# Two fused transformer layers: the stage between them is split between the end of the first and the start of the second

## The diff under test

The middle block goes away. Silu, product, sum and LayerNorm of tiles 0-3 move into layer 0's draining steps, each stage of a tile one slot after the other, with their four transposes as "N" pieces on TensorE; x, s and layer 1's first three weight units are loaded in layer 0, and those units split there. Silu of tiles 4-7 stays in layer 0; their product, sum, LayerNorm and transposes stand among layer 1's first projections and in its first slot. Layer 1's loads have a new order, and |W| and sign(W) of the binary weights move from VectorE to ScalarE. Layer 0's q/k tiles get addresses that layer 1's weights share. Cut to its core:

```diff
+NORM_TURNS = ((NS + 1, 2), (NS + 2, 0), (NS + 2, 1), (NS + 2, 2))
...
+            if at in NORM_TURNS:
+                put_other(at, ("N", NORM_TURNS.index(at), 0, 0))
...
+        added_at = {t: s * 3 + p for s in range(NS, NS + 3) for p in range(3) for kind, g, t in done[s][p]
+                    if kind == "D" and g == NI // GI - 1}
+        assert sorted(added_at) == list(range(NT))
+        at_plus = lambda n, upto: {q: [t for t in range(upto) if added_at[t] + n == q] for q in range(3 * NS, 3 * NS + 12)}
+        SWISH, WEIGH, STATS, NORM = at_plus(1, NT), at_plus(2, 4), at_plus(3, 4), at_plus(4, 4)
...
+                    for t in WEIGH.get(3 * s + p, ()):
+                        sp.wait_ge(summed1, t + 1)
+                        sp.dma_start(d["x1"][t * P:(t + 1) * P, :], x_in[:, t, :]).then_inc(x1_stored, 16)
+                if s == NS - 4:
+                    sp.wait_ge(s_done, NS - 4)
+                    for u in range(3):
+                        sp.dma_start(pre_raw[:, u, :], d["w1"][0, u, :, :]).then_inc(pre_loaded[u], 16)
+                if s == NS - 1:
+                    sp.wait_ge(gp_full, full_no["U", NI - 1, 1])
+                    sp.dma_start(x_in[:, :, :], d["x"][0:HALF, :].rearrange("(t p) n -> p t n", p=P)).then_inc(in_loaded[0], 16)
+                    sp.wait_ge(s_stored, 16 * 2 * SK)
+                    for b in range(2):
+                        sp.dma_start(s_in[:, b * SK:(b + 1) * SK, :], d["s0"][b, :, :, :]).then_inc(in_loaded[1 + b], 16)
+            sp.wait_ge(x1_stored, 16 * 4)
...
+            def turn_norm(t):
+                out = bank(("N", t, 0))
+                pe.wait_ge(ln1.normed, t + 1)
+                ln1.pe_turn_into(pe, t, out).then_inc(ln1.turned, 1)
...
+            def swish1(t):
+                act.wait_ge(added, NT * (NI // GI - 1) + t + 1)
+                act.activation(facc[:, t, :], facc[:, t, :], ACT.Silu).then_inc(swished1, 1)
+
+            def pre_hi(u):
+                act.wait_ge(pre_loaded[u], 16)
+                act.wait_ge(s_done, NS - 4)
+                act.copy(w1_h[:, u, :], pre_raw[:, u, :]).then_inc(c_w_hi, 1)
...
+                if (b, j) == (B - 1, 1):
+                    dve.wait_ge(deq_lo, len(JOBS))
+                elif SK * b + j >= 1:
                     dve.wait_ge(s_stored, 16 * (SK * b + j))
-                dve.tensor_copy(s_out[:, :], held(use)).then_inc(s_copied, 1)
+                dve.tensor_copy((s_last if (b, j) == (B - 1, 1) else s_out)[:, :], held(use)).then_inc(s_copied, 1)
+
+            def weigh1(t):
+                dve.wait_ge(swished1, t + 1)
+                dve.wait_ge(in_loaded[1 + t // SK], 16)
+                dve.tensor_tensor(facc[:, t, :], facc[:, t, :], s_in[:, t, :], ALU.mult).then_inc(weighed1, 1)
...
+                        elif kind == "N":
+                            ln1.dve_lo(dve, a)
+                    for t in NORM.get(3 * s + p, ()):
+                        if t == 0:
+                            dve.wait_ge(deq_lo, len(JOBS))
+                        ln1.dve_norm(dve, t)
+                    for t in STATS.get(3 * s + p, ()):
+                        dve.wait_ge(summed1, t + 1)
+                        ln1.dve_stats(dve, t)
+                    for t in WEIGH.get(3 * s + p, ()):
+                        weigh1(t)
...
-def combine_and_normalise(nc, sem, d, xnT_h, xnT_l, ident, mhalf, facc):
-
-    with ExitStack() as ctx:
...
+                    for t in WEIGH.get(3 * s + p, ()):
+                        pool.wait_ge(weighed1, t + 1)
+                        pool.wait_ge(in_loaded[0], 16)
+                        pool.tensor_tensor(x_in[:, t, :], x_in[:, t, :], facc[:, t, :], ALU.add).then_inc(summed1, 1)
+                    for t in STATS.get(3 * s + p, ()):
+                        ln1.pool_rstd(pool, t)
+                    if s == NS - 1:
+                        pool.wait_ge(deq_lo, len(JOBS))
+                        pool.wait_ge(c_w_hi, p + 1)
+                        pool.tensor_tensor(w1_l[:, p, :], pre_raw[:, p, :], w1_h[:, p, :].bitcast(F32),
+                                           ALU.subtract).then_inc(c_w_lo, 1)
...
+        ORDER[0, 0] = [("tv", 0), ("q", 0, 2), ("ln", 2), ("q", 0, 3), "turn01", ("f", 2), "turn2", ("ln", 3), ("f", 3), "pv", None]
+        FIRST = [("k", 0), ("q", 0, 0), ("q", 0, 1), ("alpha",), ("v", 0), ("ln", 0), ("f", 0), ("f", 1), ("ln", 1)]
...
+            for dst, src in ((cos, d["cos"]), (sin, d["sin"])):
                 sp.dma_start(dst[:, :], src).then_inc(const_loaded, 16)
+            sp.dma_start(causal[:, :], d["causal"]).then_inc(causal_loaded, 16)
+            sp.wait_ge(s_stored, 16 * 3 * SK)
+            sp.dma_start(gate[:, 4:4 + SK, :], d["s0"][2, :, :, :]).then_inc(s4_loaded[0], 16)
+            sp.dma_start(x4[:, :, :], d["x"][HALF:T, :].rearrange("(t p) n -> p t n", p=P)).then_inc(x4_loaded, 16)
+            load(3)
             for k in range(KT):
                 sp.dma_start(bin_w[:, k, :], d["w_bin"][k * P:(k + 1) * P, :]).then_inc(bin_loaded[k], 16)
-            load(2)
-            load(3)
+            sp.wait_ge(s_stored, 16 * 4 * SK)
+            sp.dma_start(gate[:, 4 + SK:4 + 2 * SK, :], d["s0"][3, :, :, :]).then_inc(s4_loaded[1], 16)
+            load(4)
             sp.dma_start(bias[:, :], d["bias"].partition_broadcast(P)).then_inc(bias_loaded, 16)
-            for n in range(4, len(LOADS)):
+            load(5)
+            for i in range(4):
+                sp.wait_ge(summed4, i + 1)
+                sp.dma_start(d["x1"][(4 + i) * P:(5 + i) * P, :], x4[:, i, :]).then_inc(x1_stored, 16)
+            for n in range(6, len(LOADS)):
                 load(n)
...
+                if J == 1:
+                    pe.wait_ge(ln.lo, 4)
...
-            for u in range(3):
-                split((0, u))
             rope_hi(("k", 0))
+            split((0, U_V))
+            for k in range(KT):
+                act.wait_ge(bin_loaded[k], 16)
+                act.activation(size[:, k, :], bin_w[:, k, :], ACT.Abs).then_inc(sized, 1)
+            rope_hi(("q", 0, 0))
+            for k in range(KT):
+                act.activation(sign[:, k, :], bin_w[:, k, :], ACT.Sign).then_inc(signed, 1)
+            rope_hi(("q", 0, 1))
             gp_in(act, ("alpha",))
             act.mul(alpha[:, :], held(("alpha",)), 1.0 / D).then_inc(alpha_set, 1)
-            split((0, U_V))
-            rope_hi(("q", 0, 0))
-            rope_hi(("q", 0, 1))
+            value_copy(0)
+            ln.act_hi(act, 0)
             split((0, 4))
             split((0, 5))
+            ln.act_hi(act, 1)
...
+            def weigh(i):
+                dve.wait_ge(s4_loaded[i // SK], 16)
+                dve.tensor_tensor(acc[:, 4 + i, :], acc[:, 4 + i, :], gate[:, 4 + i, :], ALU.mult).then_inc(weighed4, 1)
+
+            def stats(i):
+                dve.wait_ge(summed4, i + 1)
+                ln.dve_stats(dve, i)
+
+            dve.wait_ge(const_loaded, 32)
             rope(("k", 0))
-            for k in range(KT):
-                dve.tensor_scalar(below[:, k, :], bin_w[:, k, :], 0.0, None, ALU.is_lt).then_inc(less, 1)
-                dve.wait_ge(less, k + 1)
-                dve.scalar_tensor_tensor(sign[:, k, :], bin_w[:, k, :], 0.0, below[:, k, :], ALU.is_gt, ALU.subtract).then_inc(signed, 1)
-                if k % 2:
-                    rope(("q", 0, k // 2))
+            weigh(0)
+            weigh(1)
+            rope(("q", 0, 0))
+            stats(0)
+            rope(("q", 0, 1))
+            ln.dve_norm(dve, 0)
+            weigh(2)
+            stats(1)
+            weigh(3)
+            ln.dve_norm(dve, 1)
+            stats(2)
             dve.wait_ge(alpha_set, 1)
+            ln.dve_lo(dve, 0)
             add(("f", 0))
+            ln.dve_norm(dve, 2)
             add(("f", 1))
+            stats(3)
+            ln.dve_lo(dve, 1)
+            ln.dve_norm(dve, 3)
+            dve.wait_ge(causal_loaded, 16)
...
+            def join(i):
+                pool.wait_ge(weighed4, i + 1)
+                pool.wait_ge(x4_loaded, 16)
+                pool.tensor_tensor(x4[:, i, :], x4[:, i, :], acc[:, 4 + i, :], ALU.add).then_inc(summed4, 1)
...
-        layer0(nc, sem, d, xnT_h, xnT_l, ident, mhalf, sums)
-        combine_and_normalise(nc, sem, d, xnT_h, xnT_l, ident, mhalf, sums)
-        layer1(nc, sem, d, xnT_h, xnT_l, ident, sums)
+        shared = [sem(n) for n in ("s_stored", "x1_stored", "c_w_hi", "c_w_lo")]
+        late_at, w1_h, w1_l = layer0(nc, sem, d, xnT_h, xnT_l, ident, mhalf, early_at, sums, shared)
+        layer1(nc, sem, d, xnT_h, xnT_l, ident, mhalf, early_at, late_at, w1_h, w1_l, sums, shared)
```

More of the change, by code:

```diff
@@ L95, in __init__ @@
             sem(f"ln{tag}_{n}") for n in ("stats", "moments", "shifted", "rstd", "normed", "turned", "hi", "lo"))
-        (self.x_of, self.st, self.mv, self.ve, self.rs, self.mhalf, self.xn, self.ps,
-         self.xnT_h, self.xnT_l, self.ident) = bufs
```

(126 more changed lines are left out.)

126 lines of the change are left out of this document (40 added, 86 removed).

## What the kernel has to compute

```python
x  = hidden_states                       # 4 x 256 x 512, that is 8 tiles of 128 tokens
xn = layernorm(x)
s  = L0_attention(xn)                    # 32 heads of 16, clipped qkv, q/k LayerNorm, ALiBi, causal
g  = silu(L0_ffn(xn))                    # gate/up/down with dequantized int4 weights, 512 -> 1792 -> 512
x  = x + s * g                           # between the layers ...
xn = layernorm(x)                        # ... and this
s  = L1_attention(xn)                    # 32 query heads, 8 key/value heads of 128, rotary, causal
g  = silu(xn @ (mean|W| * sign(W)).T + bias)
return x + s * g
```

## Baseline

| | |
|---|---|
| median of 3 runs | 1214.88 us (1213.05 to 1216.36) |
| profiled execution, time / span | 1217.24 / 1215.0 us |
| TensorE (PE) busy | 1126.3 us, 93% |
| VectorE (DVE) busy | 856.0 us, 70% |
| ScalarE (ACT) busy | 562.9 us, 46% |
| GpSimd (POOL) busy | 579.9 us, 48% |

### One profiled run, no edit

How to read it: one execution, slowest core, us unless ns; L and a number is a source line. 1 busy time by engine, 2 the same in 40 slices (tenths; PEclk the granted TensorE clock), 3 DMA queues, 4 the chain that set the end, 5 groups by cost and what they waited for, 6 DMA issues and landing times.

```text
span 1215.0 us, 19756 instructions
## 1 busy us (share of the span) xinstructions
PE 1126.3 (93%) x6680; PEld 922.1 (76%) x6680; DVE 856.0 (70%) x2383; ACT 562.9 (46%) x1413; POOL 579.9 (48%) x433
## 2 busy tenths in 40 slices
PE   7997899998999999269999999999999999999998
PEld 5785677876877877147788888788888888888886
DVE  7976676666667675666777677767676767676777
ACT  4435545454455452215544545445535454454343
POOL 5766755353546330444734543626436336355241
PEclk9999899999999999679999999999999999999999
DMA  7266554635444320530110300201102002011021
GB/s 261 86 197 194 166 174 118 186 88 139 144 135 139 106 70 1 207 128 18 53 36 1 87 1 19 70 1 53 35 1 81 8 18 70 2 44 44 1 88 70
DMA packets 47587, 101.37 MB, mean 83 GB/s; under 512 B 6016, under 2 KB 14848, under 8 KB 47488
## 3 DMA queue, kind: packets, MB, share of 16 engines
q1 hardware_dynamic: 47488, 100.11, 27.2%
HBM read 85.40 MB, written 14.68 MB: 82 GB/s over the span
## 4 chain that ended last, share of the span: by engine, by line
PE 33%; DVE 9%; ACT 6%; POOL 4%; issue 3%; DMA 2%; SPq 0%; DVEq 0%; ACTq 0%; POOLq 0%
PE c_gp L144 8%; PE c_gp L146 7%; PE c_gp L145 7%; ACT c_pr L1443 5%; DVE c_cross L1539 3%; PE c_gp L1383 3%; POOL c_w_l L1681 3%; PE c_s_ps L1356 2%; PE c_t_ps L1373 2%; DMA c_w_raw<-in_w 1%; DVE c_p_l L1578 1%; PE c_gp L1387 1%; DVE c_pr L1571 1%; POOL c_q_rot L1691 1%; DVE c_q_rot L1546 1%
## 5 line engine op out<-in xcount | busy, mean ns | idle before, releaser
L144 PE MATMUL c_gp<-xnT_h,c_w_h 128*128 128x512 f32 x384 | 156.1, 406 | 9.3 <-POOL c_w_l L1681 9.3
L146 PE MATMUL c_gp<-xnT_h,c_w_l 128*128 128x512 f32 x384 | 153.1, 399 | 0.0
L145 PE MATMUL c_gp<-xnT_l,c_w_h 128*128 128x512 f32 x384 | 153.0, 398 | 0.0
L1681 POOL TENSOR_TENSOR c_w_l<-c_w_raw,c_w_h 128x512 fp32r<-128x512 f32 x80 | 104.1, 1307 | 70.4 <-ACT c_w_h L1418 70.4
L1443 ACT ACTIVATE c_pr<-c_pr,c_negm 128x128 f32<-128x128 f32 (+1 forms) x256 | 113.0, 443 | 40.6 <-DVE c_negm L1561 40.5
L741 ACT ACTIVATE a_pr<-a_pr,a_negm 128x128 f32<-128x128 f32 (+1 forms) x256 | 98.9, 449 | 57.3 <-DVE a_negm L874 57.3
L1691 POOL TENSOR_TENSOR c_q_rot<-c_q_rot,c_cross 128x512 f32<-128x512 f32 x64 | 82.8, 1293 | 83.6 <-DVE c_q_rot L1546 83.5
L880 DVE TENSOR_TENSOR a_pT_l<-a_t_ps,a_pT_h 128x384 f16<-128x384 f32 x128 | 71.1, 555 | 60.9 <-ACT a_pT_h L747 58.5
L1539 DVE TENSOR_TENSOR c_cross<-c_gp,c_sin 64x512 f32<-64x512 f32 x160 | 110.2, 689 | 3.6
L144 PE MATMUL c_gp<-c_w_h,c_oT_h 128*128 128x512 f32 x256 | 105.1, 410 | 8.3 <-DVE c_v_l L1550 8.1
L1561 DVE CUSTOM_DVE_ANT_0 c_pr<-c_s_ps,c_causal 128x128 f32<-128x128 f32 (+1 forms) x256 | 73.8, 353 | 40.2 <-PE c_s_ps L1356 40.0
(11 more groups left out here) (175 smaller groups left out, 3116.2 us busy)
## 6 DMA issues: line engine op xcount, KB each, us to landing
c_w_raw<-in_w SPq DMA_DIRECT2D x80, 256.0 KB, 2.6
a_qT<-qs SPq DMA_DIRECT2D x64, 128.0 KB, 3.7
a_kT<-qs SPq DMA_DIRECT2D x64, 128.0 KB, 3.8
a_raw_z<-in_gu_z SPq DMA_DIRECT2D x14, 512.0 KB, 4.9
a_raw_w<-in_gu_w SPq DMA_DIRECT2D x14, 512.0 KB, 3.6
a_raw_s<-in_gu_s SPq DMA_DIRECT2D x14, 512.0 KB, 4.3
qs<-a_qs_h SPq DMA_DIRECT2D x16, 256.0 KB, 2.5
qs<-a_qs_l SPq DMA_DIRECT2D x16, 256.0 KB, 2.3
```

The costliest lines, as they stand in the source:

```text
L144: pe.matmul(out, lh, rh, start=(k == ks[0]), stop=False)
L145: pe.matmul(out, lh, rl, start=False, stop=False)
L146: last = pe.matmul(out, ll, rh, start=False, stop=(k == ks[-1]))
L1681: pool.tensor_tensor(w_l[:, u, :], w_raw[:, n % RAW, :], w_h[:, u, :].bitcast(F32), ALU.subtract).then_inc(w_lo, 1)
```

## Expected

TensorE was taken to bound both layers, except in the 39.1 us seam between them. Terms: -39.1 + 6 (drain) + 3 (border) + 3 (opening) + 1 (first slot) = -26 us, giving 1189 us, range 1179 to 1199.

## Measured

The edit saved 1.1% of the run time.

The changed kernel takes 1203.13 us (median of four, 1200.1 to 1204.41), the kernel before 1215.62 (also of four): a ratio of 0.9893, 95% interval 0.9879 to 0.9907. That is 12.5 us faster by the medians, about half of the forecast 26, and outside the range of 1179 to 1199. The profiled execution's span went from 1215.0 to 1201.8 us.

A forecast was written before the change was run, and what follows sets the result against it.

The forecast's parts named there:

- The drain: Layer 0's last steps: its last matmul 6 us later, with 11.2 us of new VectorE work against about 7.7 us free.
- The first slot: Layer 1, from its first scores to the next slot's: 1 us more, for the other two transposed tiles.
- The opening: Layer 1, first projection to first scores: 28 us instead of 25.0, with about 5 us of waiting for queued weights.
- The way to a slower kernel that I had named: Waits for tiles 0-3, queued loads and a falling TensorE clock cost over 39 us, about 1220 us; chance of slower 0.02.
- drain and border: Layer 0's last down projections to layer 1's first projection: 27.55 us (18.55 + 6 + 3), border about 3 instead of 39.1.

## Review

### Why the prediction was wrong

The direction and the mechanism of the gain were right. TensorE had 39.1 us between layer 0's last matmul and layer 1's first with nothing but eight tiles' transposes, and the change cut this to 2.3 us; I had expected 3. This is the cause of the gain. The size was wrong: of those 36.8 us, 12.0 came back in the drain of layer 0 (its last steps), 10.3 in the first slot of layer 1 and 2.5 in layer 1's opening ahead of that slot, so that the span fell by 13.2 us and not by 26.

- **The drain, forecast to grow by 6 us, grew by 12.0: the first term that was mis-sized.** I had named TensorE's waits in order for the four normalised tiles, but took the size from VectorE's new work (11.2 us) against its free time (7.7 us). What counted was the order in the queues: TensorE came to tile 0's transposes and waited 3.67 us, then 2.17 us for the attention output of the last eight heads, whose scaling stood behind the same tiles' work on VectorE, then 1.15 us, and ran old matmuls at the lower clock meanwhile. With the same operations in another order (these heads first, means, variances and scaling one slot later with four buffers, all four transposes last) the stretch from the last down projections to layer 1 fell from 32.87 to 25.62 us, with VectorE as busy as before (20.5 and 20.9 us). The kernel took 1194.42 us, 6.9 us less than the changed kernel by the ratios. Which of these moves did most was not parted. Swapping only GpSimd's roots and sums took 1.95 us off the stretch and nothing measurable off the time, 1200.87 us.
- **The first slot, forecast to grow by 1 us, grew by 10.3: the second term that was mis-sized.** I priced two tiles' transposes. I did not follow the three PSUM banks, which the results of TensorE use in turn: an inserted use shifts every later one. The projection of q head 3, the slot's second, landed on the bank of the V transposes, which VectorE frees only after the slot's softmax work. In the kernel before, a matmul of the gate had that bank next, and waited 1.37 us. Now TensorE stood 7.15 us, and then issued 12 matmuls 0.43 us apart instead of 0.23. By the rows, longer waits make 6.8 us of the 10.3 (7.15 and one of 0.98, against 1.37) and the 12 slow matmuls some 2.4, an estimate; the transposes are the smallest part. With this projection ahead of the inserted transposes the slot went from 27.76 to 23.23 us, against 17.48 before the change, and the kernel took 1197.05 us. With the mask besides ahead of tile 7's LayerNorm the slot took 21.98 us and the kernel 1196.28 us, no clear gain. The remaining 4.5 us were not isolated.
- **The opening, put at 28 us, took 27.54, in part by luck.** TensorE waited 5.17 us for the binary weights, against 5 forecast, and the wait for V weights, 3.09 us before, was gone, as I had said. But the alpha matmuls after the wait took 6.53 us against 3.59 before, at the lower clock, which I had not priced. The three projections ahead of them and V's ran faster than before by some 3 us (an estimate from the starts of their matmuls), as they now found the higher clock. I had named that gain and given it no size. The two nearly cancelled.
- **The way to a slower kernel that I had named was made of real mechanisms.** It held that waits in order, queued loads and a clock that falls in each hole cost over 39 us together. Drain, first slot and opening gave back 24.8 us, the moved work included.

Both repairs together, the drain's order and the slot's, brought 1191.88 us (ratio 0.9804), 10.8 us below the changed kernel by the ratios. So most of the missing gain had gone into two orders of work. That this ends within 3 us of my 1189 is partly luck: with both repairs the drain and border came out 1.9 us shorter than forecast (25.61 against 27.55), and the first slot 4.8 us longer (23.28 against 18.48).

### What to carry to other kernels

Work moved into a stage with idle engines is not priced by their idle time alone: follow each in-order queue, and ask which old work, ready earlier, now stands behind the new. An inserted use of a rotating PSUM buffer moves every later use to another bank; look up who frees that bank, and when. Where one long hole becomes several short ones, count the matmuls after each at the lower clock too.

### What the runs showed of the hardware

**VectorE slowed beside GpSimd.** In layer 1's opening of the changed kernel the LayerNorm scaling of a 128x512 tile took 0.55 us where it began 0.18 us ahead of a GpSimd subtraction of the same shape, and 1.50 us where it began 0.08 us behind one. The rows of the two engines:

```profile
516.03 0.55 DVE L114 TENSOR_SCALAR c_gate<-c_x,c_mv,c_rs 128x512 f32<-128x512 f32 x1 [0.95 <-POOL c_rs L108]
...
521.61 1.50 DVE L114 TENSOR_SCALAR c_gate<-c_x,c_mv,c_rs 128x512 f32<-128x512 f32 x1 [1.68 <-POOL c_rs L108]
```

```profile
516.21 1.49 POOL L1791 TENSOR_TENSOR c_q_l<-c_q_rot,c_q_h 128x512 fp32r<-128x512 f32 x1 [0.21 <-ACT c_q_h L1485]
...
521.53 1.29 POOL L1791 TENSOR_TENSOR c_q_l<-c_q_rot,c_q_h 128x512 fp32r<-128x512 f32 x1
...
```

The slow scaling ends at 523.11, after GpSimd's end at 522.82. Where the scaling came first, it was GpSimd's operation that took longer, 1.49 us for 1.29. The Trainium skill, "SBUF — State Buffer", section "SBUF: two separate sides", says that VectorE and GpSimd share a pair of ports under an exclusive lock: for some VectorE operations, whichever engine starts first holds the pair for its whole instruction, and the other waits. These rows agree: 0.95 us more beside an operation that had begun just before. The run that swapped GpSimd's roots and sums in layer 0's drain moved such work: tile 0's scaling took 0.55 us in the changed kernel, where GpSimd was idle, and 0.89 us there, where a residual sum had begun 0.74 us earlier:

```profile
478.26 0.89 DVE L114 TENSOR_SCALAR a_xn<-a_x_in,a_mv,a_rs 128x512 f32<-128x512 f32 x1
```

```profile
477.52 2.76 POOL L1178 TENSOR_TENSOR a_x_in<-a_x_in,sums 128x512 f32<-128x512 f32 x2
```

**The clock fell with short waits.** In the changed kernel the granted clock averaged 0.67 in the 10 us that hold the 5.17 us wait, 0.62 in the 10 us that hold the end of the 7.15 us wait and the matmuls after it, and 0.64 in the drain from 480 to 490 us, with its waits of 3.67, 2.17 and 1.15 us. After the 7.15 us wait neighbouring matmuls stood 0.43 us apart at 1.2 GHz instead of 0.23 at 2.4 GHz. With the drain in better order, without a wait over 1.1 us before the last transposes and with one of 2.01 us behind them, the granted clock from the last down projections to layer 1 was 1.00. Nor did it take a wait of 5 us: with q head 3's projection moved ahead, the waits of the first slot were 1.58 and 2.08 us, and the granted clock was 0.50 in the 5 us behind the second (539 to 544 us). The Trainium skill, "TensorE: Matmul & The Clock Gate", section "What's actually happening", says that the default state is throttled and that activity releases it. The traces agree: after the 7.15 us wait the granted clock was 0.50 from 541.6 to 547.0 us, while the 12 slow matmuls ran, and 0.90 in the 3 us behind them.
